# Causal mask of the attention maxima: added by VectorE within its maximum instead of by TensorE, from the eighth chunk on

**Trace summary.** One profiled execution on the slowest core, in us unless ns is written; L12 is line 12 of the kernel. 1 busy time (PEld: TensorE's weight loads), 2 busy tenths in 40 slices (PEclk: granted clock), 3 DMA queues, 4 the chain that ended last, 5 costly groups with the idle time before them and its releaser, 6 DMA issues.

```text
span 808.0 us, 14598 instructions
## 1 busy us (share of the span) xinstructions
PE 676.2 (84%) x5094; PEld 352.3 (44%) x5094; DVE 602.2 (75%) x1353; ACT 452.6 (56%) x922; POOL 206.0 (25%) x211
## 2 busy tenths in 40 slices
PE   4409779899999969999999997999887898899970
PEld 1108224323232324455554442334334456799970
DVE  7534999999999967878787877778323796888715
ACT  4110005676767647766767675888673365387741
POOL 7900000000000057131222220000000187366770
PEclk9655558999999989999999998899998799699995
DMA  6998520101010100123231312000006011154435
GB/s 153 155 196 184 118 47 1 47 1 48 11 57 1 57 1 3 55 68 67 52 96 41 68 35 59 2 2 1 3 1 206 3 46 53 49 73 63 65 31 159
DMA packets 58946, 48.08 MB, mean 60 GB/s; under 512 B 5753, under 2 KB 52601, under 8 KB 58393
## 3 DMA queue, kind: packets, MB, share of 16 engines
q1 hardware_dynamic: 48122, 37.41, 18.9%
q0 software_dynamic: 10752, 9.73, 8.1%
HBM read 27.92 MB, written 19.00 MB: 58 GB/s over the span
## 4 chain that ended last, share of the span: by engine, by line
PE 48%; DVE 26%; DMA 10%; issue 7%; ACT 4%; POOL 3%; SPq 1%; ACTq 0%; POOLq 0%; DVEq 0%
DVE part_max L1178 14%; PE bank L1663 13%; PE bank L1648 8%; PE bank L1629 6%; DMA acc_d<-arena,add_to 4%; DMA k_d<-arena 3%; PE bank L1580 2%; PE bank L1652 2%; PE bank L1590 2%; PE bank L1762 2%; PE bank L1633 2%; PE bank L1722 2%; ACT arena L987 2%; DMA sums_d<-arena,token_of 2%; POOL acc_d L919 2%
## 5 line engine op out<-in xcount | busy, mean ns | idle before, releaser
L987 ACT ACTIVATE arena<-bank 128x512 f32<-128x512 f32 (+3 forms) x640 | 298.9, 539 | 187.7 <-PE bank L1652 109.5
L1178 DVE TENSOR_REDUCE part_max<-bank 128x1 f32<-128x512 f32 (+3 forms) x640 | 350.9, 602 | 45.3 <-PE bank L1633 21.2
L1629 PE MATMUL bank<-k_stack,q_stack 60*128 60x512 bf16 (+3 forms) x640 | 184.6, 381 | 42.3 <-DVE part_max L1178 21.6
L1648 PE MATMUL bank<-q_stack,k_stack 60*128 60x512 bf16 (+3 forms) x640 | 172.2, 358 | 4.0 <-ACT arena L987 2.6
L1663 PE MATMUL bank<-arena,v_aug 128*32 128x512 f32 (+3 forms) x1280 | 154.4, 555 | 6.3 <-ACT arena L987 5.9
L1629 PEld LDWEIGHTS bank<-k_stack,q_stack 60*128 60x128 bf16 x640 | 49.1, 95 | 157.8 <-DVE part_max L1178 119.9
L1648 PEld LDWEIGHTS bank<-q_stack,k_stack 60*128 60x128 bf16 x640 | 49.7, 95 | 70.4 <-ACT arena L987 59.0
L919 POOL DMA_INDIRECT acc_d<-arena,add_to x39 | 60.8, 1559 | 36.3 <-ACT arena L1067 27.2
L1633 PE MATMUL bank<-hide_q,ident_b 64*128 64x128 bf16 x512 | 68.9, 238 | 0.0
L1652 PE MATMUL bank<-hide_k,ident_b 64*128 64x128 bf16 x512 | 58.3, 222 | 0.0
L899 POOL DMA_INDIRECT sums_d<-arena,token_of x16 | 25.4, 1589 | 121.1 <-DVE arena L1310 107.2
(11 more groups left out here) (269 smaller groups left out, 821.0 us busy)
## 6 DMA issues: line engine op xcount, KB each, us to landing
arena<-in_fc_dram SPq DMA_DIRECT2D x32, 256.0 KB, 2.9
q_stack<-q_d SPq DMA_DIRECT2D x8, 384.0 KB, 7.3
rows_d<-arena SPq DMA_DIRECT2D x3, 890.5 KB, 6.9
lay1b<-rows_d SPq DMA_DIRECT2D x13, 205.5 KB
acc_d<-zeros SPq DMA_DIRECT2D x2, 1088.0 KB, 5.9
q_stack<-in_w_dram SPq DMA_DIRECT2D x1, 2048.0 KB, 9.3
arena<-acc_d SPq DMA_DIRECT2D x8, 256.0 KB, 4.9
q_d<-arena SPq DMA_DIRECT2D x4, 384.0 KB, 7.7
```

Source lines behind the costliest of these rows:

```text
L987: act.activation(probsT[:, n % NP, lo:QC], bank[2 + n % 3][:, lo:QC], ACT.Exp).then_inc(probsT_ready, 1)
L1178: dve.reduce_max(part_max[:, k % 3, j % 2 * (G // 2) + j // 2, a, kc:kc + 1], bank[MAX_BANKS[n % 3]][:, 0:w], AX.X).then_inc(max_read, 1)
L1629: mm = pe.matmul(bank[MAX_BANKS[n % 3]][:, 0:w], q_stack[rows, c, slot, P * a:P * (a + 1)], k_stack[rows, g, QC * kc:QC * kc + w], start=T ...
L1648: mm = pe.matmul(bank[2 + n % 3][:, lo:QC], k_stack[rows, g, P * kt:P * (kt + 1)], q_stack[rows, c, slot, lo:QC], start=True, stop=True)
```

**Timings so far.**

| | before |
|---|---|
| median of 3 runs | 811.76 us (811.55 to 815.99) |
| the profiled execution's own time / its span | 809.74 us / 808.0 us |
| busy over the span: PE, DVE, ACT, POOL | 676.2, 602.2, 452.6, 206.0 us |
| busy in 80 to 140 us: PE, DVE, ACT | 49.93, 56.88, 10.76 of 60 us |
| busy in 200 to 260 us: PE, DVE, ACT | 55.91, 58.47, 41.56 of 60 us |
| busy in 320 to 380 us: PE, DVE, ACT | 58.23, 48.70, 37.74 of 60 us |
| busy in 440 to 500 us: PE, DVE, ACT | 54.67, 46.91, 39.06 of 60 us |
| busy in 500 to 560 us: PE, DVE, ACT | 57.08, 47.17, 48.75 of 60 us |
| sum of two operands on DVE, 128x512 f32, one from a bank (L1489) | 689 ns each |

**Computes.**

```python
scores = jnp.einsum('bhgqd,bhkd->bhgqk', qg, k) * scale
rel = jnp.arange(S)[None, :] - jnp.arange(S)[:, None]
bias = slopes.reshape(KVH, G, 1, 1) * rel
bias = jnp.where(jnp.tril(jnp.ones((S, S), dtype=bool)), bias, -jnp.inf)
attn = jax.nn.softmax(scores + bias[None], axis=-1)
out = jnp.einsum('bhgqk,bhkd->bhgqd', attn, v)
```

**Patch.** A tile `hide_wide` [128, 512] is filled once with zeros and with -1e30 above the diagonal of its last 128 columns. In diagonal maxima units of chunks 7 to 15, TensorE leaves out the two mask products, and VectorE takes the maximum of scores plus `hide_wide` in one instruction, which also writes the sum back to the bank. VectorE waits once for the constants. The constants of the scheduling function follow, so the order of the units changes too.

```diff
+HIDDEN_BY_VECTOR = 7
@@ scheduling function
-            done = self.on_half(j % 2, start, STREAM * width + (2 * STREAM * P + 0.03 if diagonal else 0.01))
+            by_product = diagonal and not (kind == "max" and k >= HIDDEN_BY_VECTOR)
+            done = self.on_half(j % 2, start, STREAM * width + (2 * STREAM * P + 0.03 if by_product else 0.01))
             if kind == "max":
-                self.max_read[n] = self.on_vector(done, 0.147 + 1.05e-3 * width)
+                self.max_read[n] = self.on_vector(done, (0.147 if by_product or not diagonal else 0.29) + 1.05e-3 * width)
@@ tiles
+        hide_wide = rest1[:, 7168:7168 + QC]
@@ GpSimd
+                    pool.memset(hide_wide[:, :], 0.0)
...
-                    pool.engine_nop().then_inc(consts_ready, 1)
+                    diagonal = hide_wide[:, QC - P:QC]
+                    pool.affine_select(out=diagonal, in_=diagonal, compare_op=ALU.is_ge, fill=HIDDEN, base=0,
+                                       pattern=[[-1, P]], channel_multiplier=1).then_inc(consts_ready, 1)
@@ VectorE
+                    if n == 0:
+                        dve.wait_ge(consts_ready, 1)
                     dve.wait_ge(max_ps, n + 1)
-                    dve.reduce_max(part_max[:, k % 3, j % 2 * (G // 2) + j // 2, a, kc:kc + 1], bank[MAX_BANKS[n % 3]][:, 0:w], AX.X
-                                   ).then_inc(max_read, 1)
+                    best = part_max[:, k % 3, j % 2 * (G // 2) + j // 2, a, kc:kc + 1]
+                    scores = bank[MAX_BANKS[n % 3]][:, 0:w]
+                    if kc == c and k >= HIDDEN_BY_VECTOR:
+                        dve.tensor_tensor_reduce(scores, scores, hide_wide[:, QC - w:QC], 1.0, LOWEST,
+                                                 ALU.add, ALU.max, best).then_inc(max_read, 1)
+                    else:
+                        dve.reduce_max(best, scores, AX.X).then_inc(max_read, 1)
@@ TensorE
-                    diagonal = kc == c
+                    hidden = kc == c and k < HIDDEN_BY_VECTOR
...
-                    if diagonal:
+                    if hidden:
                         for u in range(2):
                             mm = pe.matmul(bank[MAX_BANKS[n % 3]][:, w - P:w], ident_b[mask_rows, u, :],
                                            hide_q[mask_rows, u, :], start=False, stop=True, skip_group_check=True)
```

**After the run.** Change in run time: +0.61%.

The changed kernel took 819.04 us (median of 20 runs, 811.6 to 822.95) against 814.09 us for the kernel before in 20 runs of its own (809.69 to 816.34). The ratio of after to before is 1.0061, interval 1.004 to 1.0083: about 5 us slower, outside the predicted range of 799 to 815 us and on the other side of the kernel before. The profiled execution took 818.25 us, and its span is 816.5 us.

The account below looks back on a forecast made before the run. TensorE, in turn with ScalarE's exponentials, was taken as the bound. From the time of the kernel before, a gain of 5 to 6 us, less 0 to 2 us for later banks, with a few us of scatter, gave 806.5 us, range 799 to 815.

Parts of the forecast that it names:

- That TensorE, in turn with ScalarE, bounds the stage, and VectorE has slack: From chunk 7, about 285 to 576 us: waits mostly through TensorE; VectorE busy some 47 of each 60 us.
- That 144 pairs of mask products are worth 7 to 8 us of the array, 5 to 6 us of gain: Diagonal maxima, chunks 7 to 15: removed pairs free 7 to 8 us of TensorE, gaining 5 to 6 us.
- That the combined instruction costs 0.14 us a unit, 20 us on VectorE, and 0 to 2 us of time: VectorE, 144 diagonal maxima: 0.14 us each above plain, 20 us within 38.0 us idle; time cost 0 to 2 us.
- That the order, scheduled anew, adds a few us of scatter: Order of the units, rescheduled with the new costs: a few us of scatter.
- The way to a slower kernel: VectorE: combined instruction 0.3 us or more dearer, 43 us in all, array waits, near 822 us.
- the likeliest case of the prediction: Whole kernel: time within 1% of the kernel before, chance 0.54.

**Why the prediction was wrong.**

The main cause of the slowdown is the order of the units, not the mask. The order of all units is fixed by a function that simulates the engines, and the change gave it new constants. The kernel before with only these new constants, which change the order and no instruction, took 1.0061 times the time (1.0029 to 1.0093), as the changed kernel did (1.0061, 1.004 to 1.0083). The changed kernel's instructions in the old order took 0.9997 (0.9961 to 1.0032). So the two effects add up, and the second is about nil. The forecast of 806.5 us was 12.5 us short of the 819.04 measured. Some 5 us of this is the order, some 5 us is the gain that did not come, and 2.3 us is the kernel before itself, put at 811.76 us from 3 runs where 20 runs have 814.09.

- *That TensorE, in turn with ScalarE, bounds the stage, and VectorE has slack:* this held. After the change VectorE's maxima have 4.3% of the chain of waits between 285 and 618 us (4.6% before, 6.0% with the changed instructions in the old order), and the array's products have the largest shares.
- *That 144 pairs of mask products are worth 7 to 8 us of the array, 5 to 6 us of gain:* this step failed in its size (and 144 x 0.1 us is 14.4 us, not 15). Against a kernel with the combined instruction and the mask products too, taking the 288 products away gave 2.8 us (ratios 1.0031 and 0.9997), with overlapping intervals. The span can be split in two: the most that the lower clock can have cost, and the rest, which is the span times the mean granted clock. The rest fell from 715.3 to 709.6 us, but the cost of the clock rose from 99.0 to 101.8 us. For the whole exchange of instructions, against the kernel before, the rest fell by 5.2 us (714.8 to 709.6) and the cost of the clock rose by 5.0 (96.8 to 101.8), each good to 1 to 1.5 us, as the mean granted clock went from 0.881 to 0.875. The span stayed: 811.4 us against 811.6. The prediction had no term for the clock.
- *That the combined instruction costs 0.14 us a unit, 20 us on VectorE, and 0 to 2 us of time:* the instruction's term was mis-sized. VectorE's busy time rose by 8.7 us, 0.06 us a unit, since the accumulator's read (0.14 us) overlaps its neighbours. The effect on the time, 1.0031 (1.0000 to 1.0062) with the mask added twice, is about 2.5 us, a little over what was allowed. The forecast of 806.5 us lies 5.3 us under the 811.76 of before, so next to nothing was taken off for this.
- *That the order, scheduled anew, adds a few us of scatter:* this is the step that failed in kind and turned a gain into a loss. The term was put at zero in the mean, without a reason. It was an effect of its own, 0.6% or 5 us, seen in the 12 runs of the kernel with only the order changed, and as large as the expected gain. It could have been noticed: the diff doubles the fixed term of a maximum in the function that fixes the order, and every engine follows that order strictly. A third order, made without that term, measured 1.0025; whether other new orders would have been faster is not shown.
- *The way to a slower kernel* was sought in a VectorE that becomes the bottleneck, near 822 us. The time came close to that number by another route. That it stayed within 1% of the kernel before, the likeliest case of the prediction, was luck as well: an order's cost and a missing gain, neither of them expected, happened to be small.

How the clock falls is seen in one place of the changed kernel. TensorE stood for 3.66 us while VectorE waited for the experts' sums, worked on them and only then took the next maxima. The granted clock was 1.00 from 484 to 487.9 us and 0.50 from 491.6 to 494.5 us, and the score products after the pause took 0.61 to 0.63 us each where 0.39 us is usual (rows of its timeline, start and duration):

```profile
486.22 0.38 PE L1661 MATMUL bank<-q_stack,k_stack 60*128 60x512 bf16 x1
487.06 1.06 PE L1676 MATMUL bank<-arena,v_aug 128*32 128x512 f32 x8 [0.47 <-ACT arena L993]
491.79 0.61 PE L1642 MATMUL bank<-k_stack,q_stack 60*128 60x512 bf16 x1 [3.66 <-DVE part_max L1192]
492.19 0.63 PE L1661 MATMUL bank<-q_stack,k_stack 60*128 60x512 bf16 x1
```

The Trainium skill, TensorE: Matmul & The Clock Gate, section "What's actually happening", says that the low rate is the default and that activity releases it. The trace agrees in direction at this pause. The kernel before has the same pause, so this place does not explain the difference between the kernels:

```profile
499.98 0.61 PE L1629 MATMUL bank<-k_stack,q_stack 60*128 60x512 bf16 x1 [3.25 <-DVE part_max L1178]
```

What stays open: which steps of the new order cost the time. The work that ScalarE has done lags behind the kernel before by 2.3 us at 330 us of the span, 1.2 us at 375 and 3.4 us at 510, so the lag does not arise at one place. Two kernels that exchanged only the places of the experts' steps between the orders took 5% more in either direction (ratios 1.0502 and 1.0486), so the parts cannot be judged one by one. With only the array's constant changed in the scheduling function the ratio was 1.0025 (1.0000 to 1.0050), which hints that the VectorE constant is some half of it, but does not prove it. That the granted clock is lower with the exchanged instructions is seen in the runs' means; why it falls was not tested, and how it divides between the products removed and the combined instruction is not clear of the noise.

**What to carry to other kernels.**

Where a cost model inside the kernel fixes the order of the work, a change of one constant there is a second change, and it has to be measured apart from the instructions: here it made up the whole slowdown. If instructions are exchanged near such a schedule, first try them in the frozen old order. A few us of work taken off an array that is busy nine tenths of the time need not shorten the span: here 5.2 us less at the full clock came with a lower granted clock and the same span. So compare span times clock as well as the span.

**What the runs showed of the hardware.**

- The combined add and maximum with its result in an accumulator is two VectorE instructions, 714 + 141 ns at 128x512, but raises busy time by only about 0.06 us over a plain maximum (683 ns at that size): the read overlaps.
- With 288 small products taken from TensorE and the combined instruction on VectorE, TensorE's mean granted clock was 0.875 in place of 0.881 (12 and 29 runs), and again 0.875 in place of 0.881 in the new order (20 and 12 runs). With the combined instruction and the products both, it was 0.878. Among 29 runs of one and the same kernel the span and the mean clock are tied (correlation -0.78; 806.8 us at 0.888, 818.3 us at 0.875): much of the scatter between runs goes with the clock.
- The engines' order acts as a whole: putting 83 of its 1662 steps 6 to 30 exponentials earlier, with every instruction the same, cost 5% (855.32 against 813.17 us).
